# A graph network's dense halves: the third step's rows go through the other PSUM tensor, and a copy of node states moves half a round forward

### What is the reference?

```python
x = _layernorm(x + _L0_gnn_ref(x, edge_index, W1, b1, W2, b2))   # two graph convolutions, then a sigmoid
x = _layernorm(x + _L1_gnn_ref(x, edge_index, weight, w_ih, w_hh, b_ih, b_hh))

def _L1_gnn_ref(node_embed, ...):
    x = node_embed                                   # 50000 nodes x 128
    for l in range(4):
        m = x @ weight[l]
        agg = segment_sum(m[src], dst)               # 12500 edges, sorted by dst
        gi, gh = agg @ w_ih.T + b_ih, x @ w_hh.T + b_hh
        r = sigmoid(i_r + h_r)
        z = sigmoid(i_z + h_z)
        n = tanh(i_n + r * h_n)
        x = (1.0 - z) * n + z * x
    return x + node_embed
...
```

### What does the change do?

In halves 37 to 48, the third step's states are turned back into pG instead of pM (in half 49 it stays pM), and ScalarE copies them from there. The turn waits for the readers of pG in this half, instead of for the messages' sigmoid. The wait for the copy of the third step moves from the next half's first turn into pM to ahead of the first use of pG. ScalarE's copy of the receiving nodes' states (`second_states`) runs in the half in which TensorE turned them (odd), behind the reset gate of the second step of block d, instead of in the next (even) half. The waits of the last two halves follow.

```diff
--- before.py
+++ after.py
@@ -1042,7 +1042,8 @@
                     reset(d, 0, x1T)
                 if d + 1 < D:
                     pe.wait_ge(sig_ready, d + 2)
-                    pe.wait_ge(e_ready[2], d - 1)
+                    if d == KEPT + 1:
+                        pe.wait_ge(e_ready[2], d - 1)
                     back(MU, xT, JD, sb_filled)
                 if even:
                     new(d, 0, x1T)
@@ -1056,8 +1057,10 @@
                         pe.wait_ge(v_ready, d - 1)
                     elif d + 1 < D:
                         pe.wait_ge(u_ready, d + 2)
+                    elif d < D:
+                        pe.wait_ge(x1_ready, D)
                     else:
-                        pe.wait_ge(e_ready[2], d - 1)
+                        pe.wait_ge(e_ready[0], D)
                     back(MU, h2, JD, t_filled[1])
                 if even:
                     update(d, 0, x1T)
@@ -1067,6 +1070,9 @@
                     pe.wait_ge(e_ready[1], d)
                     pe.wait_ge(ld_xr[d % 2], 16 * (d // 2 + 2))
                     turn(MU, xr[d % 2], JD, xt_filled)
+                if d > KEPT + 1:
+
+                    pe.wait_ge(e_ready[2], min(d - 1, D - 1))
                 i = hop2(d, 1)
                 if i is not None:
                     second_back(i)
@@ -1100,15 +1106,13 @@
                     first_layer(zmm_filled)
                 if odd:
                     pe.wait_ge(h_ready, done(d - 1, 2))
-                    if d + 2 < D:
-                        pe.wait_ge(sig_ready, d + 3)
-                    elif d + 1 < D:
-                        pe.wait_ge(x1_ready, d + 2)
-                    elif d < D:
-                        pe.wait_ge(e_ready[0], d + 1)
+                    if d < D:
+                        for k, signal, first in ((1, g_ready, 1), (0, agg_ready, NC + 1), (3, hE_ready, 1)):
+                            if hop2(d, k) is not None:
+                                pe.wait_ge(signal, first + hop2(d, k))
                     else:
                         pe.wait_ge(e_ready[1], d)
-                    back(MU, h2, JD, t_filled[2])
+                    back(MG if d < D else MU, h2, JD, t_filled[2])
 
 
             def rows_in(q):
@@ -1251,7 +1255,8 @@
                 act.wait_ge(t_filled[k - 1], e + 1)
                 if n >= 2:
                     act.wait_ge(st_stg[n % 2], 16 * (n // 2))
-                nc.scalar.activation(flat(stg[n % 2][:, :, :]), MU[:, :], ACT.Identity).then_inc(e_ready[k - 1], 1)
+                of = MG if k == 3 and KEPT < d < D else MU
+                nc.scalar.activation(flat(stg[n % 2][:, :, :]), of[:, :], ACT.Identity).then_inc(e_ready[k - 1], 1)
 
             def norm2(e, part):
                 if part == 0:
@@ -1392,7 +1397,7 @@
                 if even:
                     reset(d, 0)
                 i = hop2(d, 4)
-                if i is not None:
+                if i is not None and d == KEPT + 1:
                     second_states(i)
                 i = hop2(d, 3)
                 if i is not None:
@@ -1420,6 +1425,9 @@
                 if even:
                     staged(d, 1)
                     reset(d, 2)
+                i = hop2(d, 3)
+                if i is not None:
+                    second_states(i)
                 i = hop2(d, 1)
                 if i is not None:
                     second_gate(i)
```

### What does the profiler show before the change?

How to read it: one execution, slowest core, us unless ns; L and a number is a source line. 1 busy time by engine, 2 the same in 40 slices (tenths; PEclk the granted TensorE clock), 3 DMA queues, 4 the chain that set the end, 5 groups by cost and what they waited for, 6 DMA issues and landing times. The chain is left out here.

```text
span 2432.3 us, 28668 instructions
## 1 busy us (share of the span) xinstructions
PE 2204.3 (91%) x8302; PEld 1194.5 (49%) x8302; DVE 2003.0 (82%) x3988; ACT 1665.4 (68%) x2549; POOL 1369.9 (56%) x1237
## 2 busy tenths in 40 slices
PE   5888999989999999999998989979999999988991
PEld 3444555545555555555554545544545545544440
DVE  4666789978899999999998888868787787789992
ACT  4566787877887888888887878755445445456662
POOL 4878888878861444444443332227627637457656
PEclk8999999999999999999999999989999999999995
DMA  4223445535454444444443333233323333353321
GB/s 140 80 88 128 158 146 181 169 129 165 155 162 135 157 144 153 152 156 155 156 155 139 134 139 135 106 121 96 87 81 106 87 88 111 93 163 107 93 73 43
DMA packets 220717, 307.94 MB, mean 127 GB/s; under 512 B 29476, under 2 KB 157210, under 8 KB 220306
## 3 DMA queue, kind: packets, MB, share of 16 engines
q1 hardware_dynamic: 187842, 255.66, 31.0%
q0 software_dynamic: 31360, 50.38, 8.3%
q10 hardware_dynamic: 1360, 0.07, 0.0%
HBM read 126.92 MB, written 180.36 MB: 126 GB/s over the span
## 5 line engine op out<-in xcount | busy, mean ns | idle before, releaser
L813 PE MATMUL pU<-hT,whT 128*128 128x512 f32 x1608 | 763.7, 609 | 70.4 <-ACT zS L1180 60.0
L813 PEld LDWEIGHTS pU<-hT,whT 128*128 128x128 f32 x1608 | 290.0, 193 | 378.0 <-issue 319.7
L1180 ACT ACTIVATE rS<-pU,brz 128x1024 f32<-128x1024 f32 (+2 forms) x309 | 289.1, 936 | 169.1 <-PE pU L1151 93.3
L1180 ACT ACTIVATE zS<-pU,brz 128x1024 f32<-128x1024 f32 (+2 forms) x309 | 286.4, 927 | 42.0 <-PE pU L813 27.4
L1559 DVE SCALAR_TENSOR_TENSOR rS<-pU,b,rS 128x1024 f32<-128x1024 f32 x183 | 233.3, 1275 | 61.9 <-ACT rS L1180 33.0
L626 POOL TENSOR_SCALAR rsP<-agP 128x16 f32<-128x16 f32 (+1 forms) x49 | 44.5, 907 | 412.5 <-DVE agP L1541 365.5
L813 PE MATMUL pU<-x1T,whT 128*128 128x512 f32 x588 | 272.5, 593 | 0.0
L1476 ACT ACTIVATE rS<-rS,b 128x512 f32<-128x512 f32 (+1 forms) x126 | 90.2, 715 | 238.9 <-DVE rS L1961 193.4
L1575 DVE TENSOR_TENSOR dS<-dS,zS 128x1024 f32<-128x1024 f32 x183 | 223.0, 1218 | 22.4 <-ACT zS L1180 7.6
L1568 DVE TENSOR_TENSOR dS<-hT,rS 128x1024 f32<-128x1024 f32 x134 | 163.4, 1219 | 94.6 <-ACT rS L1193 93.9
L1193 ACT ACTIVATE rS<-rS,b 128x1024 f32<-128x1024 f32 x183 | 209.3, 1144 | 40.8 <-DVE rS L1559 39.3
(11 more groups left out here) (238 smaller groups left out, 4452.7 us busy)
## 6 DMA issues: line engine op xcount, KB each, us to landing
tx<-stg SPq DMA_DIRECT2D x147, 512.0 KB, 2.8
xr<-in_x_dram SPq DMA_DIRECT2D x49, 512.0 KB, 3.7
tx<-xn SPq DMA_DIRECT2D x49, 512.0 KB, 3.0
xf<-tx SPq DMA_DIRECT2D x36, 512.0 KB, 4.6
out_dram<-vO SPq DMA_DIRECT2D x36, 512.0 KB, 5.5
tx<-stg SPq DMA_DIRECT2D x72, 256.0 KB, 2.2
xr<-tx SPq DMA_DIRECT2D x26, 256.0 KB, 2.8
xd_d<-hE SPq DMA_DIRECT2D x12, 512.0 KB, 5.6
```

The costliest lines, as they stand in the source:

```text
L813: ins = nc.tensor.matmul(to[:, b * 512:(b + 1) * 512], whT[:, c * P:(c + 1) * P], h[:, b * 512:(b + 1) * 512], start=True, stop=True)
L1180: return nc.scalar.activation(to, of, ACT.Sigmoid, bias=bias)
```

### What were the times without the change?

| | |
|---|---|
| median of three runs | 2434.63 us (2434.26 to 2435.15) |
| profiled execution, its time and its span | 2434.22 us, 2432.3 us |
| TensorE (PE) busy | 2204.3 us, 91% |
| VectorE (DVE) busy | 2003.0 us, 82% |
| ScalarE (ACT) busy | 1665.4 us, 68% |
| GpSimd (POOL) busy | 1369.9 us, 56% |
| 1440 to 1500 us: PE, DVE, ACT busy | 55.20, 49.59, 44.87 us of 60, granted clock 1.00 |
| 1560 to 1630 us: PE, DVE, ACT busy | 56.98, 45.44, 45.53 us of 70, granted clock 0.93 |

### Faster or slower?

Change in run time: -0.44%.

| | before | after |
|---|---|---|
| median | 2435.15 us (2434.26 to 2436.15, 5 runs) | 2424.59 us (2420.36 to 2426.76, 5 runs) |
| ratio | | 0.9956, 95% interval 0.9941 to 0.9970 |
| span of the profiled execution | 2432.3 us | 2424.8 us |

A forecast was written before the change was run, and what follows sets the result against it. It took TensorE, the busiest engine in halves 37 to 50, to be held up by a loop through ScalarE and VectorE. 7 - 1.5 = 5.5 us, off 2434.6, gave 2429.0 us, range 2421.5 to 2433.5.

The forecast's parts named there:

- the right cause: Halves 37 to 50: TensorE stands 1.3 us before the third step's turn-back in ten halves, 13.0 us, for the messages' sigmoid.
- The wait for the third step's copy: Removing TensorE's wait for ScalarE's copy of the third step's rows was said to change nothing, judging by the waits.
- The even halves: With the turn in pG, VectorE's sum z comes earlier: about 1.4 us won, 7 us in five such halves.
- The odd halves: Moved copy (1.01 us) delays tanh about 1.0 us, of which about 0.55 reaches VectorE: loss 0.3 us, 1.5 in five.
- The end of the stage: The end of the changed stage, ahead of the edge groups, may give about 1 us either way; not in the sum.
- All three terms: Even halves win 7 us, odd halves lose 1.5 us, the end of the stage about 1 us either way.
- the case that the odd halves win too: If the odd halves also gain instead of losing 0.3 us each, the time is near 2422 us.

### Why was the prediction right in its direction and half its size?

- **The main cause: a wait for a PSUM tensor that did not have to be the same one.** In the kernel before, TensorE turned the third step's rows into pM, where the messages' sigmoid still had to be read, and stood 1.3 us before that turn in ten halves, 13.0 us in all. Turned into pG they need not wait for it. With everything changed but this wait kept, the kernel took 2434.26 us against 2434.13 us of the kernel before, timed again beside it, ratio 1.0000; without the wait the ratio is 0.9956. So the prediction named the right cause, and that is shown. Only part of the 13.0 us comes back, since other waits take its place.

- **The bubble in the trace.** The same 1.30 us gap returned in ten halves, with TensorE's next turn waiting for the sigmoid that empties the tensor. The Trainium skill, Perfetto Trace Analysis, "Optimization Strategy", says that such a regular gap "can mean there isn't enough SBUF/PSUM for the next tile to be allocated". The runs agree as far as one tensor goes: the turn into the second one took the gap away with the same instructions.

- **The wait for the third step's copy costs nothing.** The prediction said so. This wait, ahead of the next half's first turn into pM, was put back alone into the changed kernel, which then took 2426.02 us, ratio 0.9962 to the kernel before: the gain stayed.

- **The even halves were forecast at 1.4 us each, and gave 1.6 us.** From one of VectorE's sums z to the next they went from 26.72 to 25.08 us, five of them 8.1 us instead of the 7 us forecast. From the first-layer product to z it is 1.48 us less, as read from the gaps. The other 0.16 us were not in the sum. With the turn into pG in the even halves alone, and the moved copy left where it was, they took 25.22 us, so that part came with the rest of the change; the kernel took 2427.40 us, ratio 0.9972, most of the gain.

- **The odd halves were the step that failed.** The prediction let the moved copy of the receiving nodes delay the second step's tanh and the first-layer product by about 1.0 us and VectorE by 0.55 us, and made every odd half 0.3 us longer. They became 0.15 to 0.23 us shorter. (The copy had to move with the turn: in an odd half the turn into pG waits for it, by `hE_ready` in the diff.) Ahead of its sigmoid of zD, ScalarE had been waiting for VectorE, as the kernel before shows in its own rows:

```profile
1424.26 1.10 ACT L1180 ACTIVATE rS<-pU,brz 128x1024 f32<-128x1024 f32 x1
...
1425.71 1.06 ACT L1278 ACTIVATE zD<-zD 128x1024 f32<-128x1024 f32 x1 [0.35 <-DVE zD L1722]
```

  From the reset gate to the sigmoid of zD it was 1.45 us before and 1.91 us after (1421.66 to 1423.57), with a copy of 1.01 us put between: the 0.35 us of idle time and the overlap with the neighbours took the rest. Of the delay little reached VectorE, because VectorE had been busy with another sum until 0.42 us after the tanh (ScalarE's `rS<-rS,b`) was done. Before:

```profile
1427.58 1.14 ACT L1193 ACTIVATE rS<-rS,b 128x1024 f32<-128x1024 f32 x1
...
1427.92 1.22 DVE L1730 TENSOR_TENSOR zD<-zD,xd 128x1024 f32<-128x1024 f32 x1
...
1429.05 1.22 DVE L1568 TENSOR_TENSOR dS<-hT,rS 128x1024 f32<-128x1024 f32 x1
```

  and after:

```profile
1425.32 1.22 DVE L1738 TENSOR_TENSOR zD<-zD,xd 128x1024 f32<-128x1024 f32 x1
1425.42 1.15 ACT L1197 ACTIVATE rS<-rS,b 128x1024 f32<-128x1024 f32 x1
1425.58 1.98 PE L807 MATMUL pM<-xT,W 128*128 128x512 f32 x4 [0.78 <-ACT x1T L1251]
...
1426.60 1.23 DVE L1576 TENSOR_TENSOR dS<-hT,rS 128x1024 f32<-128x1024 f32 x1
```

  Counted from z, tanh started 0.43 us later (20.64 us instead of 20.21), the first-layer product 0.44 us later (20.80 instead of 20.36), and VectorE's product behind the tanh only 0.14 us later (21.82 instead of 21.68). Before, VectorE had come to the next z 0.29 us ahead of TensorE's rows. In the changed kernel these rows are done near 1431.03 and VectorE comes later, at 1431.89, so the 0.14 us are paid out of the 0.29 us, and z moves forward. With the copy moved and the turn still in pM, TensorE's rows came later instead, and the odd halves were 0.43 to 0.52 us longer, the even ones 40 to 46 unchanged.

- **Copies in a row overlap.** The moved copy lasts 1.01 us, but the next ScalarE instruction starts 0.91 us after it. The Trainium skill, ScalarE: Activation LUTs, "What ACT_TABLE_LOAD costs", has back-to-back activations overlap by about 93 ns. The rows agree, with 0.10 us: in the changed kernel the copy starts at 1422.66 and the next instruction at 1423.57.

- **What stops the odd halves from winning as much is VectorE.** In the changed kernel z starts right behind the statistics of the receiving nodes, 1.90 us after TensorE began the turn that z reads, where 1.08 us had been enough before. With half of these statistics left out, 0.78 us of VectorE's work, the odd halves took 26.3 us instead of 27.1. That kernel took 2418.45 us, ratio 0.9933 to the kernel before; of the 6.75 us that its stage lost against the changed kernel, 3.9 us lie in the odd halves, and the rest is not shown to come from the statistics.

- **The end of the stage was left at "about 1 us either way".** The prediction put it at nothing in its sum. There the moved copy earns back much of what it costs: the edge stage's first turn had waited 1.39 us for pG to be emptied of the last receiving nodes. With the copy moved alone VectorE's wait behind that turn fell from 4.57 to 2.92 us, the end was 1.39 us shorter, and the whole kernel was as fast as before (ratio 0.9997). In the changed kernel the end was 0.56 us shorter. In that execution the last 30 us of the stage ran at a granted clock of 0.81, against 0.87 with the copy alone, which fits the missing 0.83 us; what set the clock is not shown.

- **The sum.** Forecast: 7 - 1.5 = 5.5 us. By the traces: 8.1 us in the even halves, 0.7 us in the odd ones, 0.4 us in half 37, 0.6 us at the end, 9.7 us in the stage. The 4.2 us above the forecast are 1.1 us of the even halves, 2.6 us of the odd ones, which were to cost 1.5 us and gave 1.1, and 0.6 us at the end. The medians give 10.6 us, and the interval of the ratio reaches from 7.3 to 14.4 us (0.30% and 0.59% of 2435.15), so the two agree. All three terms missed on the same side. The measured 2424.59 us lies nearer to the 2422 us that the prediction gave for the case that the odd halves win too than to its 2429 us.

### What carries over to other kernels?

A gap that returns in each round before one engine's instruction, released by the copy that empties a buffer, is worth trying on another buffer; then count the round from one fixed instruction to the next of its kind on the engine behind it, since the gain ends where that engine has no wait left. An instruction moved ahead of others on an engine is to be priced after the idle time right behind its new place, and then against the work that hides it on the next engine: here 1.01 us became 0.46 us, and then 0.14 us. A reader of a shared buffer that is moved forward can pay at the other end, where the next stage waits for that buffer.

### What did the runs show of the hardware?

**A small GpSimd instruction took 1 us longer in some halves than in others.** The normalisation's small instructions on GpSimd, on the same 128x8 rows, took about 1.25 and 2.73 us in halves 40 to 46 of the kernels before and after, and 0.24 and 1.67 us in half 39. Half 41 of the changed kernel:

```profile
1411.37 1.25 POOL L627 TENSOR_SCALAR nmP<-agP 128x8 f32<-128x8 f32 x1
1412.59 2.73 POOL L629 TENSOR_TENSOR rsP<-rsP,mhalf 128x8 f32<-128x8 f32 x1
```

Half 40 of the kernel with half the node statistics, and VectorE beside it:

```profile
1383.97 0.24 POOL L627 TENSOR_SCALAR nmP<-agP 128x8 f32<-128x8 f32 x1
1384.17 1.67 POOL L629 TENSOR_TENSOR rsP<-rsP,mhalf 128x8 f32<-128x8 f32 x1
1384.24 1.23 DVE L1583 TENSOR_TENSOR dS<-dS,zS 128x1024 f32<-128x1024 f32 x1 [0.46 <-DVE dS L1576]
1385.50 1.22 DVE L1594 TENSOR_TENSOR hT<-dS,rS 128x1024 f32<-128x1024 f32 x1
```

ScalarE's normalisation waited 1.39 us for GpSimd there, against 2.77 us in half 40 of the changed kernel, and half 40 took 23.79 us where the other even halves 42 to 46 took 25.19, shorter by as much. In that half VectorE started its product 0.46 us late. The Trainium skill, SBUF — State Buffer, "SBUF: two separate sides", has VectorE and GpSimd lock one another out of a pair of ports when VectorE reads two tensors of SBUF and GpSimd reads SBUF too, for the whole instruction of whoever came first. The rows fit it in part. The late product has two such inputs and starts 0.03 us after the 0.24 us instruction ends, and in half 41 the 1.25 us instruction ends 0.10 us after a VectorE product of that kind (1411.29 to 1412.52). But in half 40 the same VectorE product ran wholly beside the 1.67 us instruction that had started 0.07 us ahead of it, which a lock over the whole instruction would not allow; the spans of GpSimd are rough. No run here takes the overlap away, so the cause is not shown.

**The clock makes a microsecond in one half.** Half 38 took 28.67 us at a granted clock of 0.94 in the kernel before, and 27.62 us at 1.00 with only the copy moved, though that change left the even halves 40 to 46 at 26.7 us. In both, TensorE had stood 1.92 us before the same eight gate products. Before:

```profile
1333.02 5.40 PE L813 MATMUL pU<-hT,whT 128*128 128x512 f32 x8 [1.92 <-ACT zS L1180]
```

With only the copy moved:

```profile
1333.58 3.70 PE L813 MATMUL pU<-hT,whT 128*128 128x512 f32 x8 [1.92 <-ACT zS L1180]
```

From 1334 to 1336 us the kernel before ran at a granted clock of 0.50, the lower of the two levels (1.2 GHz; 1.00 is 2.4 GHz). The half was at 0.94 in three of the seven traces and at 1.00 in four; why it fell in those three is not shown. The comparison of even halves therefore rests on halves 40 to 46.
